# Two exponentials of a head pair in one ScalarE instruction

**Profile.** The page is one execution under the profiler, slowest core; times in us unless marked ns, Lnnn a source line. Parts: engine busy times, 40 slices in busy tenths (PEclk is TensorE's granted clock), DMA queues, the critical chain, the costliest instruction groups (busy, mean ns, idle before and its releaser), DMA issues.

```text
span 377.0 us, 6855 instructions
## 1 busy us (share of the span) xinstructions
PE 348.4 (92%) x2218; PEld 261.5 (69%) x2218; DVE 255.7 (68%) x897; ACT 204.9 (54%) x387; POOL 163.2 (43%) x207
## 2 busy tenths in 40 slices
PE   8997697899999898977999999999999999999992
PEld 5784464566766555754776678888888888878882
DVE  5827687687779777787548478766655565458776
ACT  5975388584948676596554652563534543322221
POOL 4153149492876747496544511343333223120111
PEclk9999699899999999998999999999999999999998
DMA  7959927549391877918910500113211210001111
GB/s 261 369 91 206 181 46 129 111 88 199 66 173 37 117 151 116 233 32 175 215 54 1 176 2 1 56 61 109 74 32 61 83 28 30 0 0 57 57 56 56
DMA packets 79985, 37.57 MB, mean 100 GB/s; under 512 B 68689, under 2 KB 73169, under 8 KB 79953
## 3 DMA queue, kind: packets, MB, share of 16 engines
q1 hardware_dynamic: 77072, 35.08, 40.3%
q10 hardware_dynamic: 2880, 2.10, 2.8%
HBM read 17.24 MB, written 2.10 MB: 51 GB/s over the span
## 4 chain that ended last, share of the span: by engine, by line
PE 65%; POOL 8%; DMA 7%; ACT 7%; DVE 5%; issue 4%; SPq 2%; ACTq 0%; POOLq 0%; DVEq 0%
PE bank L918 6%; PE st_pair L920 5%; PE st_pair L919 5%; PE st_pair L918 5%; PE bank L920 5%; PE bank L1040 5%; PE bank L919 5%; PE s_pair L918 5%; PE s_pair L920 5%; PE s_pair L919 5%; DMA QT<-QS 4%; PE st_pair L1025 3%; PE bank L1144 3%; PE bank L1145 3%; POOL RQ L355 2%
## 5 line engine op out<-in xcount | busy, mean ns | idle before, releaser
L504 ACT ACTIVATE PTS<-st_pair 128x384 f32<-128x384 f32 x128 | 57.2, 489 | 27.9 <-PE st_pair L1026 22.0
L710 DVE CUSTOM_DVE_ANT_0 SM<-s_pair,K 128x128 bf16<-128x128 f32 (+1 forms) x172 | 52.2, 351 | 16.5 <-PE s_pair L1010 16.5
L373 POOL TENSOR_SCALAR_AFFINE_SELECT PTS<-PTS 128x512 f32<-128x512 f32 x64 | 40.7, 638 | 27.1 <-ACT PTS L504 26.8
L340 POOL TENSOR_TENSOR GL<-gu_raw,GH 128x1024 fp32r<-128x1024 f32 x11 | 27.0, 2451 | 58.3 <-ACT GH L544 58.3
L632 ACT ACTIVATE f_a<-f_c 128x512 f32<-128x512 f32 x22 | 13.9, 632 | 55.8 <-DVE f_c L843 55.8
L355 POOL TENSOR_TENSOR RQ<-RQ,QS 128x256 f32<-128x256 f32 x32 | 23.3, 728 | 39.4 <-ACT QS L481 39.1
L710 DVE CUSTOM_DVE_ANT_0 SM<-bank,K 128x128 bf16<-128x128 f32 x84 | 26.6, 354 | 15.3 <-PE bank L1010 15.1
L1025 PE MATMUL st_pair<-QT 113*128 113x256 bf16 x128 | 30.2, 279 | 6.7 <-ACT PTS L504 5.8
L1040 PE MATMUL bank<-PTS,V 128*32 128x128 f32 (+1 forms) x512 | 28.7, 344 | 2.9 <-POOL PTS L373 2.9
L918 PE MATMUL st_pair<-YH,GH 128*128 128x512 f32 x80 | 31.2, 390 | 0.0
L919 PE MATMUL st_pair<-YL,GH 128*128 128x512 f32 x80 | 31.1, 389 | 0.0
(11 more groups left out here) (149 smaller groups left out, 936.3 us busy)
## 6 DMA issues: line engine op xcount, KB each, us to landing
gu_raw<-wgu SPq DMA_DIRECT2D x11, 512.0 KB, 4.2
w_raw<-wqkvo SPq DMA_DIRECT2D x6, 512.0 KB, 9.1
wd_raw<-wd SPq DMA_DIRECT2D x11, 256.0 KB, 3.0
RES<-x SPq DMA_DIRECT2D x4, 512.0 KB, 4.3
out<-o SPq DMA_DIRECT2D x7, 256.0 KB, 2.0
XR<-xT SPq DMA_DIRECT2D x3, 512.0 KB, 5.6
w_raw<-wqkvo ACTq DMA_DIRECT2D x4, 256.0 KB, 4.8
QT<-QS SPq DMA_TRANSPOSE x64, 3.4
```

The costliest lines, as they stand in the source:

```text
L373: nc.gpsimd.affine_select(own, own, [[0, 4], [1, P]], ALU.is_ge, zero, base=0, channel_multiplier=-1).then_inc(S["cut"], 1)
L504: nc.scalar.activation(PTS[:, (2 * p + half) % R_PTS, 0:SW], st_pair[:, half, 0:SW], ACT.Sigmoid, scale=-1.0).then_inc(S["pr"], 1)
L710: last = nc.vector.tensor_tensor_reduce(out=SM[:, (2 * p + half) % 3, cols], in0=bS[(2 * p + half) % 3][:, cols], in1=above, scale=1.0, sc ...
```

**Timings so far.**

- median of 3 runs: 379.37 us (379.14 to 379.6)
- profiled execution, its own time: 378.68 us
- its span: 377.0 us
- mean granted TensorE clock: 0.979
- PE busy: 348.4 us (92%)
- DVE busy: 255.7 us (68%)
- ACT busy: 204.9 us (54%)
- POOL busy: 163.2 us (43%)
- 128 exponentials, L504: 57.2 us busy, 489 ns each
- chain that ended last: PE 65%, POOL 8%, DMA 7%, ACT 7%, DVE 5%, issue 4%

**Task.**

```python
xq, xk, xv = (rotary(x @ wq.T), rotary(x @ wk.T), x @ wv.T)   # heads of 16
...
scores = jnp.einsum('bqhd,bkhd->bhqk', xq, xk) * scale
scores = jnp.where(causal[None, None], scores, NEG_INF)
probs = jax.nn.softmax(scores.astype(jnp.float32), axis=-1)
out = jnp.einsum('bhqk,bkhd->bqhd', probs, xv).reshape(B, T, C) @ wo.T
...
x = _layernorm(x + attention)
inter = jax.nn.silu(gate) * up          # gate, up = (x / 128) @ w.T
inter_q = trunc(clip(inter * 128, -128, 127))
x = _layernorm(x + trunc(clip((inter_q @ w_down.T) * 128, -128, 127)))
```

**Patch.** One activation over both banks of `st_pair`, 2 x 384 columns, takes the place of two. It waits until both halves of the shifted scores are written, and TensorE writes the next pair's first half only when it has read both banks. The semaphores `stt` and `pr` count pairs where they counted halves. The DMA issue of `max_rows`, which stood between the two exponentials of a turned step, now stands behind the one. The element count, the ring of `PTS` slots and the order of everything else stay.

```diff
@@ stacks(k), SyncE
-                wait(sp, "stt", OCT * (k - OCTS) + OCT)
+                wait(sp, "stt", OCT // QPAIR * (k - OCTS) + OCT // QPAIR)
@@ cut(p), GpSimd
-                pool.wait_ge(S["pr"], 2 * p + 2)
+                pool.wait_ge(S["pr"], p + 1)
@@ ScalarE
-            def exps(p, half):
+            def exps(p):
 
                 wait(act, "pv", (2 * p - R_PTS) // 4 + 1)
-                act.wait_ge(S["stt"], 2 * p + half + 1)
-                nc.scalar.activation(PTS[:, (2 * p + half) % R_PTS, 0:SW], st_pair[:, half, 0:SW], ACT.Sigmoid, scale=-1.0).then_inc(S["pr"], 1)
+                act.wait_ge(S["stt"], p + 1)
+                r = 2 * p % R_PTS
+                nc.scalar.activation(PTS[:, r:r + 2, 0:SW], st_pair[:, :, 0:SW], ACT.Sigmoid, scale=-1.0).then_inc(S["pr"], 1)
...
                 if late:
-                    exps(g - LAG_ST, 0)
+                    exps(g - LAG_ST)
                 if turned:
                     max_rows((g - LAG_M) // 4)
-                if late:
-                    exps(g - LAG_ST, 1)
@@ shifted(p), TensorE
+                wait(pe, "pr", p)
                 for half in range(2):
-                    wait(pe, "pr", 2 * p + half - 1)
                     q = QT[g % OCTS][0:MROWS + 1, 0, (2 * j + half) % OCT, :]
                     k = QT[g % OCTS][0:MROWS + 1, 1, (2 * j + half) % OCT, :]
                     to = st_pair[:, half, :]
                     nc.tensor.matmul(to[:, 0:T], k[:, 0:P], q[:, 0:T], start=True, stop=True)
-                    nc.tensor.matmul(to[:, T:SW], k[:, P:T], q[:, P:T], start=True, stop=True).then_inc(S["stt"], 1)
+                    last = nc.tensor.matmul(to[:, T:SW], k[:, P:T], q[:, P:T], start=True, stop=True)
+                last.then_inc(S["stt"], 1)
@@ behind the last step, TensorE
-            pe.wait_ge(S["pr"], 2 * NP)
+            pe.wait_ge(S["pr"], NP)
```

**Forecast.** The prediction took TensorE to bound the attention steps. A gain of 1.5 us in turned steps less 0.8 us of lost overlap made -0.7 us, so 378.7 us, range 377.3 to 380.3.

**After the run.** The edit hardly moved the run time (-0.42%).

The kernel with the change takes 377.16 us (median of 10 runs, 375.72 to 379.26) against 379.25 us (median of 10, 376.52 to 379.82). The ratio is 0.9958, interval 0.9939 to 0.9976: about 1.6 us (0.9 to 2.3 us) faster. The profiled execution after took 377.83 us, its span is 376.1 us, and the mean granted clock 0.973. The two profiled executions are thus only 0.9 us apart, less than the medians; single executions of one kernel spread by some 3 us, so times are taken from the ratios and mechanisms from the rows.

What follows compares the result with a forecast made beforehand.

Steps and rivals of the forecast that it cites:

- What bounds the kernel, and where exponentials count: Attention steps: TensorE bounds them; exponentials reach the end only where TensorE waits for them, 5.8 us in 9 waits.
- The busy time: ScalarE's exponentials: 0.1 us saved in each of 64 pairs, about 6 us at most, nearly none off the end.
- The turned step: Steps with a DMA issue: it lies under the one instruction, ending 0.27 us earlier; five or six waits, 1.5 us gained.
- The lost overlap: Reading both banks at once: exponential starts up to 0.34 us later; four to six places at 0.15 us, 0.8 us lost.
- The sum: Whole kernel: -1.5 + 0.8 = -0.7 us, giving 378.7 us, range 377.3 to 380.3; chance of faster by over 0.2% 0.46.
- The other way: Steps with little dense work: some ten places lose 0.25 us, 2.5 us, giving 380.4 us; slower by over 0.2%: 0.21.
- The clock: Whole kernel: only the place of transposes and clock drops moved; variants unordered, each within 0.3% of before; no chance given.

**Why the prediction was right, and how near its sizes came.**

The main cause of the gain is the DMA issue that ScalarE made between the two exponentials of a pair in every fourth step (a turned step; 15 of the 64 pairs have their exponentials in one). It left a hole of about 0.35 us between them, 5.2 us in 15 places over the span, and TensorE waited on the later half. With the issue moved behind both exponentials and nothing else changed the kernel took 376.43 against 378.4 us, a ratio of 0.9947 (0.9920 to 0.9974); the change itself has 0.9958 (0.9939 to 0.9976).

- *What bounds the kernel, and where exponentials count.* The prediction said that TensorE bounds these steps and that only its 5.8 us of waits for exponentials matter. The runs bear that out: with one exponential instruction in the 49 steps without a DMA issue alone, the ratio was 1.0016 (0.9989 to 1.0042).
- *The busy time.* It forecast at most about 6 us off ScalarE's busy time and nearly none of it at the end. The exponentials went from 57.2 to 51.7 us. The prediction's 0.95 us for two halves, though, was the sum of two separate rows; back to back, two halves took 0.87 us and the one instruction takes 0.81 us, so a pair saves 0.06 us. "ScalarE: Activation LUTs" of the Trainium skill (What ACT_TABLE_LOAD costs) gives 186 ns plus 0.833 ns an element for an activation with immediate scale and bias, and about 93 ns of overlap for two back to back. By these figures merging would save some 0.09 us a pair, an estimate. The trace is near: 489 ns over 384 columns (506 by the Trainium skill's figures) and 808 over 768, 0.83 ns a column. For the saving the measured 0.06 us decides.
- *The turned step.* It forecast that the issue would lie under the one instruction and the step would end 0.27 us earlier, in five or six places, 1.5 us. The mechanism is what the runs showed. In the one step looked at in full, from the copy of the maxima to the last matmul of the shifted scores, it was 0.36 us (1.75 to 1.39). Over the whole profile TensorE's waits for exponentials in turned steps fell from 5.4 us in five steps to 3.9 us in four, which is the forecast's 1.5 us. With one instruction in the turned steps alone the ratio was 0.9956 (0.9930 to 0.9983), 1.7 us, and with the issue moved alone 2.0 us (1.0 to 3.0 us).
- *The lost overlap.* It charged 0.8 us for the waits by pair. With those waits alone and the hole still in place the kernel was slower by 1.5 us (ratio 1.0039, 1.0008 to 1.0070), and TensorE waited 7.7 us for exponentials where it had been 5.8 us. With the hole gone the same waits cost about 0.8 us (0.9969 against 0.9947), which the intervals don't separate from nothing. So the 0.8 us agrees with the runs and isn't shown by them.
- *What it left out.* A part of what TensorE saved was given back at a later wait: it stood 1.6 us in three places for the DMA of the maxima, where it had been 0.3 us in one. That DMA lands 3.3 us after its issue, and the issue stayed 0.02 to 0.05 us behind the copy of the maxima in 14 of 15 steps. The prediction had it start later with the exponential; that missed, and it was TensorE that came sooner after the issue than before.
- *The sum.* The forecast was 0.7 us faster, 378.7 us in a range of 377.3 to 380.3; 377.16 us was measured, 1.6 us faster by the ratio (0.9 to 2.3 us), just under the bottom of the range by the median; the ratio on the 379.37 us from which the forecast started gives 377.8 us, inside it. The direction and the cause were right. The forecast came out 0.9 us too small, and the runs don't say in which term: the turned steps' gain of 1.5 us lies within the 1.0 to 3.0 us of the moved issue, and the 0.8 us of lost overlap can't be told from nothing. The other way, that ten places would lose 0.25 us each, did not come about: outside the turned steps TensorE's waits for exponentials went from 0.5 to 0.9 us.

The clock is the rival that has to be set apart, since it differs between the kernels. In the two profiled executions the granted clock from 48 to 220 us was 0.98 both before and after. The shortest and longest of the 256-column matmuls of shifted scores took 271 and 421 ns before, which are the higher and the lower of the clock's two levels, 2.4 and 1.2 GHz. "TensorE: Matmul & The Clock Gate" of the Trainium skill (What's actually happening) names the same two levels. Before, the clock was at the lower one around 69 and 175 us, after around 69 us only but for longer; in the profiled execution with the issue moved alone it stayed at 1.00 from 48 to 220 us.

Over the timed executions the mean granted clock was 0.981 with the issue moved alone and 0.975 for the kernel before beside it, so part of that gain goes with the clock. It is not all of it. Taking only executions with a granted clock of 0.977 to 0.983, the mean time was 376.4 us (7 executions) with the issue moved alone and 376.1 us (5) with one instruction in the turned steps alone, against 378.1 us (19) before; it was 378.9 us with one instruction in all other steps (6), and the same with the waits by pair and the hole in place (4). At 0.972 to 0.975 the first two have only 2 and 4 executions, with 378.7 and 378.1 us against 378.7 us (9) before, too few to weigh. Whether it was the shorter waits that kept the clock up is not shown. What speaks against mere shifts, of the clock or of the transposes, is the order: all four kernels without the hole were faster, and none of the three that kept a stand for the issue gained.

**What to carry to other kernels.**

Look for the row of a DMA issue on a compute engine's queue and at the idle time called "issue" behind it: work that stands behind the issue waits for it, so put the issue behind the instructions that others wait for. Moving the issue was enough here, and it keeps the finer waits by which one bank is filled while the other is read. Merging two instructions is worth little when they already run back to back (0.06 us a pair here); check whether its gain is not that of something that stood between them.

**What the runs showed of the hardware that was not expected.**

- The DMA issue runs ahead of queued work. With both exponentials ahead of it in ScalarE's program, the issue started at 59.91 us, 0.13 us after the first exponential and 0.24 us before the second (60.15). What it waited for was the copy that it reads: in that kernel it started 0.02 to 0.05 us after the copy's end in all 15 turned steps, each time before the second exponential. Work ahead of the issue runs on under it; only what stands behind it is held, by 0.59 us of issue and about 0.1 us more (before: 61.22 + 0.59 = 61.81, next exponential 61.91).
- The same issue costs very different amounts by its place: 0.35 us of hole between two exponentials of 0.46 us, nothing behind them, and 0.72 us of idle time ahead of them. The 0.72 us are the whole way from the end of the copy to the exponential, 0.03 us to the issue, 0.59 us of issue and 0.10 us behind it, since no exponential runs meanwhile.
